# Linear attention: second scores in front of the other pair's down product, outputs in front of its second variance

**Profiler page.** How to read it: one execution, slowest core, us unless ns; L and a number is a source line. 1 busy time by engine, 2 the same in 40 slices (tenths; PEclk the granted TensorE clock), 3 DMA queues, 4 the chain that set the end, 5 groups by cost and what they waited for, 6 DMA issues and landing times.

```text
span 1370.5 us, 33114 instructions
## 1 busy us (share of the span) xinstructions
PE 1164.1 (85%) x13172; PEld 809.8 (59%) x13173; DVE 769.6 (56%) x1571; ACT 679.3 (50%) x1127; POOL 301.9 (22%) x337
## 2 busy tenths in 40 slices
PE   5798898879999988868689889979899886999982
PEld 3454554545555556867355555546555555999981
DVE  2766666565565642635457567476666545444445
ACT  3666656434555545634345445534544544565540
POOL 1302022102222140142412112011123403304206
PEclk9999998888999997989689999989999997999995
DMA  7000000021000001132500000000001001212213
GB/s 274 18 0 1 1 0 0 1 104 36 2 2 2 2 18 31 49 84 55 200 3 20 2 20 19 2 20 1 20 15 31 17 10 47 70 46 75 63 39 91
DMA packets 42030, 51.02 MB, mean 37 GB/s; under 512 B 8464, under 2 KB 36112, under 8 KB 40624
## 3 DMA queue, kind: packets, MB, share of 16 engines
q1 hardware_dynamic: 37296, 39.77, 9.0%
q0 software_dynamic: 4608, 9.45, 2.5%
HBM read 31.93 MB, written 17.27 MB: 36 GB/s over the span
## 4 chain that ended last, share of the span: by engine, by line
PE 64%; DVE 15%; ACT 8%; POOL 5%; issue 5%; DMA 2%; DVEq 0%; ACTq 0%; SPq 0%; POOLq 0%
PE ps L718 35%; PE ps L1076 6%; PE ps L1249 3%; PE ps L1128 3%; POOL big L642 2%; DVE big L2124 2%; PE ps L796 2%; ACT big L1287 2%; PE ps L786 2%; PE ps L1246 2%; PE ps L992 2%; POOL big L608 2%; PE ps L989 2%; PE ps L975 2%; PE ps L1003 1%
## 5 line engine op out<-in xcount | busy, mean ns | idle before, releaser
L718 PE MATMUL ps<-big 16*64 16x64 f32 (+6 forms) x5616 | 322.4, 284 | 23.9 <-ACT big L1287 9.0
L718 PEld LDWEIGHTS ps<-big 16*64 16x64 f32 (+4 forms) x5616 | 269.4, 160 | 86.9 <-ACT big L1287 40.9
L718 PE MATMUL ps<-big,cst 128*128 128x376 f32 (+3 forms) x400 | 165.6, 541 | 43.7 <-ACT big L1380 25.2
L718 PEld LDWEIGHTS ps<-big,cst 128*128 128x128 f32 x400 | 75.6, 211 | 104.5 <-ACT big L1380 34.1
L1287 ACT ACTIVATE big<-ps 128x744 f32<-128x744 f32 (+1 forms) x96 | 75.6, 787 | 87.1 <-PE ps L718 86.0
L1076 PE MATMUL ps<-big 128*128 x832 | 113.0, 279 | 5.2 <-DVE big L1928 2.9
L1583 DVE TENSOR_REDUCE big<-ps 128x2 f32<-128x742 f32 (+1 forms) x96 | 88.6, 928 | 48.3 <-PE ps L718 36.1
L2124 DVE TENSOR_TENSOR big<-ps,cst 128x768 f32<-128x768 f32 x64 | 58.3, 953 | 97.1 <-PE ps L718 97.1
L718 PE MATMUL ps<-big,lay 128*128 128x376 f32 x256 | 102.2, 537 | 12.6 <-DVE big L2145 7.4
L1451 ACT ACTIVATE big<-big 128x1024 f32 (+1 forms) x104 | 92.7, 892 | 39.6 <-PE ps L718 25.3
L642 POOL DMA_INDIRECT big<-slot_y,slot_no x72 | 68.0, 945 | 187.7 <-DMA slot_y<-big 167.0
(11 more groups left out here) (227 smaller groups left out, 1971.9 us busy)
## 6 DMA issues: line engine op xcount, KB each, us to landing
big<-slot_x SPq DMA_DIRECT2D x26, 256.0 KB
slot_y<-big SPq DMA_DIRECT2D x26, 256.0 KB
lay<-in_lay SPq DMA_DIRECT2D x8, 581.0 KB, 3.8
slot_x<-h_all SPq DMA_DIRECT2D x4, 1024.0 KB, 13.3
big<-in_w SPq DMA_DIRECT2D x2, 2048.0 KB, 10.6
big<-in_xcol SPq DMA_DIRECT2D x8, 289.8 KB
big<-in_wa SPq DMA_DIRECT2D x1, 2048.0 KB, 8.0
big<-in_wb SPq DMA_DIRECT2D x1, 2048.0 KB, 12.5
```

The lines of the kernel that those rows point to most:

```text
L718: return mm(out, w, x, start=True, stop=True)
```

**Starting point.**

| | before |
|---|---|
| median of 3 runs | 1372.94 us (1372.44 to 1379.47) |
| the profiled execution | 1372.26 us, span 1370.5 us |
| TensorE matmul busy | 1164.1 us (85% of the span) |
| VectorE busy | 769.6 us (56%) |
| ScalarE busy | 679.3 us (50%) |
| GpSimd busy | 301.9 us (22%) |
| chain that ended last | PE 64%, DVE 15%, ACT 8%, POOL 5%, issue 5% |

**Reference program.**

```python
def _layer(src, Wq, bq, Wk, bk, Wv, bv, Wo, bo, g1, be1, W1, bf1, W2, bf2, g2, be2):
    Q = (src @ Wq + bq).reshape(s, b, NHEAD, dk)
    K = (src @ Wk + bk).reshape(s, b, NHEAD, dk)
    V = (src @ Wv + bv).reshape(s, b, NHEAD, dk)
    phiQ = jax.nn.elu(Q) + 1.0
    phiK = jax.nn.elu(K) + 1.0
    context = jnp.einsum('sbhd,sbhe->bhde', phiK, V)
    out = jnp.einsum('sbhd,bhde->sbhe', phiQ, context)
    denom = jnp.einsum('sbhd,bhd->sbh', phiQ, phiK.sum(0))
    out = out / (denom[..., None] + EPS_ATTN)
    attn = out.reshape(s, b, d)
    out = attn @ Wo + bo
    out = _layernorm(src + out, g1, be1)
    ffn = jax.nn.relu(out @ W1 + bf1) @ W2 + bf2
    return _layernorm(out + ffn, g2, be2)
```

**Patch.** The last six parts of the interleaved list are ordered anew, for every engine that walks the list. `a` is the attention of task `t` (a[3] scores0, a[4] scores1, a[5] outputs), `b` the rest of task `t-1` (b[3] up1, b[4] down, b[5] var1). The line is used for 14 of the values of `t`: 1 to 7 and 9 to 15.

```diff
@@ -464,7 +464,7 @@
                     yield "gate_exp", g - 1
                 if layer == 1 and p == 0 and g > 0:
                     yield "place", g - 1
-                yield from (a[1], b[1], a[2], b[2], b[3], a[3], b[4], a[4], b[5], a[5])
+                yield from (a[1], b[1], a[2], b[2], b[3], a[3], a[4], b[4], a[5], b[5])
```

**Estimate beforehand.** TensorE, working strictly in list order, was taken to bound this stretch. Bare masking (21 us) and bare second norm (21 us) sum to 42 us, plus 3 us for slow running: 1418 us, range 1404 to 1434.

**After the run.** Change in run time: +4.0%.

| | before | after |
|---|---|---|
| median | 1375.41 us (4 runs, 1372.44 to 1379.47) | 1430.82 us (4 runs, 1424.36 to 1433.94) |
| ratio | 1 | 1.0403, 95% interval 1.0369 to 1.0436 |
| the profiled execution | 1372.26 us, span 1370.5 us | 1424.36 us, span 1422.6 us |
| TensorE matmul busy | 1164.1 us | 1181.5 us, for the same 13172 matmuls |

The change costs 55 us by the medians.

A forecast was written before the change was run, and what follows sets the result against it.

The forecast's parts named there:

- The masking laid bare: Second scores wait for VectorE to mask the first: 2.0 us new, less 0.46 before the outputs, 14 times, 21 us.
- The second norm laid bare: Projection waits for second variance's chain, covered only by the product's own 1.5 us: 1.75 us bare, 12 times, 21 us.
- The slow clock: After gaps TensorE can run slow: estimated 3 us in all, more if most turns meet it.
- one slow place of the kernel before: Behind a wait eight products took 4.94 us, where four take 1.53: about 1.9 us lost.
- The rival: VectorE and ScalarE finish later chains sooner, shrinking waits by what new ones add: about 1373 us; same 0.04.

**Why the prediction was right in its direction and low by 13 us.**

The forecast was 1418 us, 45 more than before; measured were 1430.82 us, 55 more. The main cause of the slowdown is that the new order takes the cover off two waits of TensorE, which bounds this stage: before the second scores it stands until VectorE has masked the first ones, and before the next projection it stands for the second layer norm. Behind the first of these stands its clock also drops. With the second scores alone moved ahead, the kernel took 1410.04 us against 1377.18 (+33 us); moving the outputs ahead as well took it to 1430.82 (about 21 us more). In the profiled executions, 52.1 us apart, the two waits grew by 22.4 and 20.9 us, TensorE was busy 17.4 us longer for the same matmuls, and 11.7 us of other stands went away.

- **The masking laid bare.** Forecast: 2.0 us new in each of the 14 turns of the list, less 0.46 us that vanish ahead of the outputs, 21 us. Measured: a stand of 2.01 us in a turn, and the waiting for the masking up by 22.4 us in all. Right.
- **The second norm laid bare.** Forecast: 1.75 us in the 12 turns that a projection follows, 21 us. Measured: 1.74 and 1.83 us in a turn, waiting up by 20.9 us. Right. With the outputs put back behind the second variance this wait was 7.4 us again, as before the change. That kernel was 20.8 us faster by the medians and 13.9 by the profiled executions; this difference also holds 5.3 us more of the unexplained stands and 3.0 us more busy time, so it is no second measure of the wait.
- **The slow clock, the step that failed by size.** It was put at 3 us in all, with "more if most turns meet it". Most did: in 11 of 14 turns TensorE ran slow behind the first stand, which cost 21 us, and over the whole kernel it was busy 17.4 us longer for the same matmuls. In one turn the clock was granted at 0.50 from 734.6 to 740.2 us, from the second scores into the down product; before, the same parts ran at 1.00. Filling the first stand with three throwaway products, with every wait kept, brought the clock of the stage from 0.93 back to 0.97 and the time from 1430.8 to 1409.7 us. The estimate rested on one slow place of the kernel before, read as a rarity, when the change was about to put a stand of 2 us into every turn. That place was also read low: eight such matmuls take 2.69 us at full clock, so their 4.94 us are 2.3 lost, not 1.9.
- **What gave something back, not foreseen.** Before, TensorE stood 15.9 us in the middle of the outputs, about 2 us at a time, for no engine. After, it stood 4.2 us. That took 11.7 us off and by luck hid most of the error in the clock: 43.3 + 17.4 - 11.7 is 49.0, where 42 + 3 was forecast. With 42 large products added to the kernel before, some 28 us by its trace, it took only 16 us longer (10 to 24), with 5 us less of such stands. That these stands are late instructions was argued, not shown.
- **The rival,** that the later chains shrink by as much, had no part: TensorE's wait for the key products of GpSimd (L681) was 6.1 us before and 7.3 after, and that for the second norm only grew.

The forecast was 13 us low. The terms above make 4 of these, and 2.5 are the median of before, which was 1372.94 us when the forecast was made and 1375.41 with the fourth run. About 3 us between the profiled executions, and 3 more between the medians, are not placed.

**What to carry to other kernels.**

In a list that interleaves two independent chains on one in-order engine, write down for every part what it waits for and what lies between: two parts that share banks need a part of the other chain between them at least as long as the other engine takes to empty these banks, and the last part of a chain needs one between it and its reader. When a wait is laid bare on TensorE, price it twice, once in its own length and once in the clock of what follows. Here the second price was paid behind the stand between products on small tiles. Throwaway products put into the wait show which of the two it is.

**What the runs showed of the hardware.**

- A stand of 2.01 us between two runs of 96 matmuls on 16x64 tiles brought the granted clock from 1.00 to 0.50 for about 5.6 us in the turn shown, and TensorE ran slow behind it in 11 of 14 turns. A stand of 1.74 to 1.83 us between products on full tiles was followed by a slow stretch in 1 of 12 turns; filling those stands too gained nothing (1410.8 against 1409.7 us). The two stands differ in length and in the tiles around them, and no run here separates the two.
- More work made the changed kernel faster: 42 products added, 21 us less.
- In runs of 192 very short matmuls TensorE stood for no engine, about 2 us at a time, in about every second turn: 15.9 us in nine times. In the kernels with longer products or waits between such runs it was less (4.2 to 10.7 us).
